# Setup with one wait per load and the first x tiles turned in it, stores that outlive the self block, and the experts' first layer in three fp32r terms

**Profiler page.** One profiled execution on the slowest core, in us unless ns is written; L12 is line 12 of the kernel. 1 busy time (PEld: TensorE's weight loads), 2 busy tenths in 40 slices (PEclk: granted clock), 3 DMA queues, 4 the chain that ended last, 5 costly groups with the idle time before them and its releaser, 6 DMA issues. The chain is left out here.

```text
span 971.3 us, 16518 instructions
## 1 busy us (share of the span) xinstructions
PE 827.4 (85%) x5488; PEld 503.2 (52%) x5488; DVE 640.9 (66%) x1078; ACT 456.0 (47%) x629; POOL 519.0 (53%) x360
## 2 busy tenths in 40 slices
PE   3768898986699999999999999999999985199930
PEld 3545565654455555555555555655565343077830
DVE  1666878776468878887888788878888457112216
ACT  1454566553446564656565555555565322033210
POOL 4121222110277777777787778686868607525432
PEclk9988999997899999999999999999999997599975
DMA  6990231213601110111011100111010011214304
GB/s 203 259 209 2 58 98 48 77 48 98 191 1 55 55 54 6 48 54 54 17 37 54 54 29 25 54 54 37 17 54 32 1 45 51 65 50 131 97 27 125
DMA packets 78394, 64.89 MB, mean 67 GB/s; under 512 B 5138, under 2 KB 66506, under 8 KB 78232
## 3 DMA queue, kind: packets, MB, share of 16 engines
q1 hardware_dynamic: 72632, 57.28, 20.6%
q0 software_dynamic: 3040, 6.11, 2.0%
q10 hardware_dynamic: 2688, 1.05, 0.5%
HBM read 35.59 MB, written 28.33 MB: 66 GB/s over the span
## 5 line engine op out<-in xcount | busy, mean ns | idle before, releaser
L1217 POOL TENSOR_TENSOR psum<-psum,probsx 128x1024 f32<-128x1024 f32 (+1 forms) x128 | 313.5, 2449 | 11.1
L395 DVE TENSOR_REDUCE halves<-mx 128x2 f32<-128x668 f32 x256 | 212.5, 851 | 72.3 <-PE mx L361 69.3
L1347 ACT ACTIVATE probsx<-sc 128x1024 f32<-128x1024 f32 x192 | 196.1, 1024 | 64.7 <-PE sc L1272 55.6
L1292 PE MATMUL sc<-probsx,v 128*64 128x512 f32 x640 | 154.7, 604 | 2.1 <-ACT probsx L1347 1.1
L1217 POOL TENSOR_TENSOR psum<-probsx 128x1024 f32<-128x1024 f32 x32 | 76.8, 2398 | 110.8 <-ACT probsx L1347 110.8
L1385 DVE RECIPROCAL rdenx<-denx 128x512 f32<-128x512 f32 x32 | 107.3, 3353 | 28.5 <-ACT denx L1357 28.5
L509 POOL TENSOR_SCALAR_AFFINE_SELECT probs<-probs 128x256 f32<-128x256 f32 x64 | 25.4, 410 | 138.7 <-ACT probs L888 138.7
L361 PE MATMUL mx<-ks,qs 64*128 64x334 f32 x512 | 83.7, 341 | 7.4 <-ACTq L237 7.4
L1292 PEld LDWEIGHTS sc<-probsx,v 128*64 128x64 f32 x640 | 39.2, 136 | 94.9 <-issue 69.6
L1266 PE MATMUL sc<-qs,ks 64*128 64x512 f32 x384 | 86.2, 442 | 0.4 <-ACT probsx L1347 0.4
L1270 PE MATMUL sc<-qs,ks 64*128 64x512 f32 x384 | 76.9, 392 | 0.0
(11 more groups left out here) (232 smaller groups left out, 1424.2 us busy)
## 6 DMA issues: line engine op xcount, KB each, us to landing
v<-vals SPq DMA_DIRECT2D x32, 384.0 KB, 3.4
vals<-vout SPq DMA_DIRECT2D x20, 512.0 KB, 3.3
w<-wpair SPq DMA_DIRECT2D x30, 256.0 KB, 4.0
xslots<-empty SPq DMA_DIRECT2D x16, 325.0 KB, 9.3
xe<-xslots SPq DMA_DIRECT2D x8, 325.0 KB, 3.2
yrows<-zero SPq DMA_DIRECT2D x4, 512.0 KB, 5.7
vals<-zero SPq DMA_DIRECT2D x4, 512.0 KB, 6.7
wf<-in_L_ffn_c_fc SPq DMA_DIRECT2D x8, 256.0 KB
```

The lines of the kernel that those rows point to most:

```text
L395: self.maxed.done(dve.tensor_reduce(self.halves[:, k, t, :], self.mx[k][:, :, 0:HALF], AX_X, ALU.max, negate=True))
L1217: summed.done(pool.tensor_tensor(psum[s][rows, :, :], probs[rows, :, 0, :] if c == 1 else psum[s][rows, :, :], probs[rows, :, c, :], ALU.add))
L1292: last = pe.matmul(o_ps[head[h], :], v[s][:, c, head[h]], probs[:, h, c, :], start=(c == 0), stop=(c == FULL - 1))
L1347: expd.done(act.activation(probs[rows, :, c, :], sc[c % 2][rows, :, :], ACT.Exp, scale=CROSS_SCALE))
```

**Starting point.**

| what | value |
|---|---|
| median of three runs | 974.57 us |
| profiled execution, its own time | 973.08 us |
| its span in the profile | 971.3 us |
| TensorE busy (matmul) | 827.4 us, 85% |
| VectorE busy | 640.9 us, 66% |
| GpSimd busy | 519.0 us, 53% |
| ScalarE busy | 456.0 us, 47% |

**Computes.**

```python
# x (4, 512, 128), ctx_1024 (4, 154, 128), all fp32
x = _layernorm(x + _L0_attn_ref(x, wq, wk_down, wv_down, wk_up, wv_up, wo))   # 8 heads, causal
x = _layernorm(x + _L0_xattn_ref(ctx_1024, x, ...))                           # 16 heads, 666 keys
x = _layernorm(x + _L0_ffn_ref(x, w_g, c_fc, c_proj))

# in the self attention the weights are independent of x:
k = einsum('bkhl,ld->bkhd', (x @ wk_down), wk_up);  v = einsum('bkhl,ld->bkhd', (x @ wv_down), wv_up)
# in the experts, 640 rows each:
h = gelu(einsum('ecd,edf->ecf', exp_batches, c_fc))      # the first layer, 128 -> 512
exp_out = einsum('ecf,efd->ecd', h, c_proj)              # the second layer, 512 -> 128
```

**Change tried.** Setup: the six loads get four semaphores and wo goes last; the identity is built first; transposes of x's first tiles, and their high and low parts, move from the self block into setup (class `Turned`), and setup now uses the memory banks of the later blocks (the allocation of `mx` and `sc` moves ahead of it). Self to cross: the tiles x1 and vout, and their semaphores, live longer; the waits for the stores move from the end of the self block to SyncE's first turns in the cross block. Experts: wf and xeT are split by VectorE into high and low fp32r parts, the first layer takes three products, `hT` and the tiles of the combine stage lie in the space of `oall`. Cut to its core:

```diff
-        pq = [m.pb(f"pq{k}", [P, 4, P]) for k in range(2)]
-        pu = m.pb("pu", [P, 2, DL])
-        pa = m.pb("pa", [P, HS, DL])
-        pv = m.pb("pv", [P, KVS, D])
+        mx, sc = C["mx"], C["sc"]
+        pq = [sc[0][:, k, :].rearrange("p (h d) -> p h d", d=P) for k in range(2)]
+        pu = sc[1][:, 0, 0:2 * DL].rearrange("p (a l) -> p a l", a=2)
+        pv = sc[1][:, 1, 0:KVS * D].rearrange("p (g d) -> p g d", d=D)
+        pa = mx[1][:, 0, 0:HS * DL].rearrange("p (h l) -> p h l", l=DL)
+        first = C["first"]
         loaded = C["loaded"]
-        loaded_self = m.sem("loaded_self")
+        wq_in, up_in, down_in, wo_in = (m.sem(n) for n in ("wq_in", "up_in", "down_in", "wo_in"))
         consts = m.sem("consts")
         turned = m.sem("turned")
         copied = m.sem("copied")
         high = m.sem("high")
+        down_high = m.sem("down_high")
...
-            sp.dma_start(wq[:], I["wq"]).then_inc(loaded_self, 16)
-            sp.dma_start(wku[:], I["wk_up"]).then_inc(loaded_self, 16)
-            sp.dma_start(wvu[:], I["wv_up"]).then_inc(loaded_self, 16)
-            sp.dma_start(wo[:], I["wo"].rearrange("(h p) n -> p h n", p=P)).then_inc(loaded_self, 16)
-            sp.dma_start(wkd[:], I["wk_down"]).then_inc(loaded_self, 16)
-            sp.dma_start(C["wvd"][:], I["wv_down"]).then_inc(loaded_self, 16)
+            sp.dma_start(wq[:], I["wq"]).then_inc(wq_in, 16)
+            sp.dma_start(wku[:], I["wk_up"]).then_inc(up_in, 16)
+            sp.dma_start(wvu[:], I["wv_up"]).then_inc(up_in, 16)
+            sp.dma_start(wkd[:], I["wk_down"]).then_inc(down_in, 16)
+            sp.dma_start(C["wvd"][:], I["wv_down"]).then_inc(down_in, 16)
+            sp.dma_start(wo[:], I["wo"].rearrange("(h p) n -> p h n", p=P)).then_inc(wo_in, 16)
...
+            pool.memset(C["ident"][:], 0.0).then_inc(consts, 1)
+            pool.wait_ge(consts, 1)
+
+            pool.affine_select(out=C["ident"][:], in_=C["ident"][:], compare_op=ALU.not_equal, fill=1.0, base=0,
+                               pattern=[[-1, P]], channel_multiplier=1).then_inc(consts, 1)
             pool.memset(zero[:], 0.0).then_inc(consts, 1)
             pool.memset(empty[:, :, 0:D + 1], 0.0).then_inc(consts, 1)
             pool.memset(empty[:, :, D + 1:ROW], 1.0).then_inc(consts, 1)
-            pool.memset(C["ident"][:], 0.0).then_inc(consts, 1)
             pool.memset(C["mask"][:], 0.0).then_inc(consts, 1)
             pool.memset(C["ones"][:], 1.0).then_inc(consts, 1)
             pool.memset(C["upper"][:], 0.0).then_inc(consts, 1)
             pool.iota(C["expert_u"][:], pattern=[[1, E]], base=0, channel_multiplier=0).then_inc(consts, 1)
-            pool.wait_ge(consts, 8)
-
-            pool.affine_select(out=C["ident"][:], in_=C["ident"][:], compare_op=ALU.not_equal, fill=1.0, base=0,
-                               pattern=[[-1, P]], channel_multiplier=1).then_inc(consts, 1)
+            pool.wait_ge(consts, 9)
...
-            pe.wait_ge(consts, 11)
-            pe.wait_ge(loaded_self, 16 * 6)
+            pe.wait_ge(consts, 2)
+            pe.wait_ge(wq_in, 16)
             for h in range(HS):
                 t = pe.transpose(pq[h // 4][:, h % 4, :], wq[:, h * D:(h + 1) * D], C["ident"][:])
                 if h % 4 == 3:
                     t.then_inc(turned, 1)
+            pe.wait_ge(up_in, 32)
             pe.transpose(pu[:, 0, :], wku[:], C["ident"][0:DL, 0:DL])
             pe.transpose(pu[:, 1, :], wvu[:], C["ident"][0:DL, 0:DL]).then_inc(turned, 1)
+            first.turn(pe, C["xs"], C["ident"])
             pe.wait_ge(copied, 3)
             for h in range(HS):
                 t = pe.matmul(pa[:, h, :], wqT[:, h, :], upT[:, 0, :], start=True, stop=True)
             t.then_inc(combined, 1)
+            pe.wait_ge(wo_in, 16)
...
+            first.low(dve)
+            dve.wait_ge(down_in, 32)
+            for c in range(4):
+                dve.wait_ge(down_high, 1 + c)
+                dve.tensor_tensor(C["wk_lo"][:, :, c * DL:(c + 1) * DL], wkd[:].rearrange("p (g l) -> p g l", l=DL),
+                                  f(C["wk_hi"][:, :, c * DL:(c + 1) * DL]), ALU.subtract).then_inc(low, 1)
             dve.wait_ge(combined, 1)
-            dve.wait_ge(loaded_self, 16 * 6)
             for c in range(2):
                 dve.wait_ge(high, 2)
                 dve.tensor_tensor(twice(C["aq_lo"], c), pa[:], f(twice(C["aq_hi"], c)), ALU.subtract).then_inc(low, 1)
-            for c in range(4):
-                dve.wait_ge(high, 3 + c)
-                dve.tensor_tensor(C["wk_lo"][:, :, c * DL:(c + 1) * DL], wkd[:].rearrange("p (g l) -> p g l", l=DL),
-                                  f(C["wk_hi"][:, :, c * DL:(c + 1) * DL]), ALU.subtract).then_inc(low, 1)
...
+            act.wait_ge(down_in, 32)
+            for c in range(4):
+                act.activation(C["wk_hi"][:, :, c * DL:(c + 1) * DL],
+                               wkd[:].rearrange("p (g l) -> p g l", l=DL), ACT.Copy).then_inc(down_high, 1)
+            first.high(act)
...
+class Turned:
+
+
+    def __init__(self, m, x_in):
+        self.x_in = x_in
+        self.xT = m.sb("xT", [P, T])
+        self.hi, self.lo = m.split("xTs", [P, T])
+        self.turned = Count(m.sem("x_turned"), 1, 0)
+        self.high_done = Count(m.sem("x_high"), 1, 0)
+        self.low_done = Count(m.sem("x_low"), 1, 0)
+        self.kept = Count(m.sem("x_kept"), 1, 0)
+
+    def turn(self, pe, xs, ident, b=0):
+        pe.wait_ge(self.x_in, 16 * b + 16)
+        for t in range(NT):
+            last = pe.transpose(self.ps[:, t * P:(t + 1) * P], xs[:, t, :], ident[:])
+        self.turned.done(last)
+
+    def high(self, act, b=0):
+        self.turned.now(act, b, 1)
+        self.high_done.done(act.activation(self.hi[:], self.ps, ACT.Copy))
+
+    def low(self, dve, b=0):
+        self.high_done.now(dve, b, 1)
+        self.low_done.done(dve.tensor_tensor(self.lo[:], self.ps, f(self.hi[:]), ALU.subtract))
+        self.kept.done(dve.tensor_copy(self.xT[:], self.ps))
...
-                                 ).then_inc(v_kept[n % VOUTS], 16)
+                                 ).then_inc(tail_kept[min(b, 1)], 16)
             x1_done.now(sp, B - 1, NT)
             sp.dma_start(C["x1all"][:, B - 1, :, :], x1[:]).then_inc(x1_kept.sem, 16)
-
-            sp.wait_ge(stored, 16 * SETUP_STORES)
-            x1_kept.now(sp, B - 1, 16)
-            for k in range(VOUTS):
-                sp.wait_ge(v_kept[k], 16 * (len(range(k, B * FULL, VOUTS)) + (2 * B if k == n % VOUTS else 0)))
...
-            turn_x(0)
...
+                    if first:
+                        for k in range(VOUTS):
+                            sp.wait_ge(C["v_kept"][k], 16 * len(range(k, B * FULL, VOUTS)))
+                        sp.wait_ge(C["tail_kept"][0], 32)
                     for x in range(2):
                         sp.dma_start(v[x][:].rearrange("p k c -> p (k c)"),
                                      C["vals"].rearrange("b s p k c -> (b s) p (k c)")[bass.ds(j - 1 + x, 1)]
                                      .rearrange("s p c -> p (s c)")).then_inc(v_in[x], 16)
+                    if first:
+                        sp.wait_ge(C["tail_kept"][1], 32 * (B - 1))
+                        sp.wait_ge(C["x1_kept"], 16 * B)
...
-        xeT = [m.sb(f"xeT{s}", [P, CAP]) for s in range(2)]
-        hT = m.sb("hT", [P, FC, CAP])
+        xeT_hi, xeT_lo = zip(*(m.split(f"xeT{s}", [P, CAP]) for s in range(2)))
+        wf_hi, wf_lo = zip(*(m.split(f"wf{s}", [P, FF]) for s in range(2)))
+        hT = C["oall"][:, 5 * TILES * D // T:5 * TILES * D // T + FC * CAP // T, :].rearrange("p a n -> p (a n)").rearrange("p (c n) -> p c n", c=FC)
...
+                wf_low.before(sp, e, 1, 2)
...
+                xe_low.now(pe, e, 2)
+                wf_low.now(pe, e, 1)
                 for c in range(FC):
                     act_done.now(pe, e, c - 1) if c >= 2 else act_done.before(pe, e, FC - 1 + c)
                     for k in range(2):
-                        ins = pe.matmul(ps_h[c % 2][:, k, 0:N2], wf[s][:, c * P:(c + 1) * P], xeT[s][:, k * N2:(k + 1) * N2],
-                                        start=True, stop=True)
+                        out, cols, rows = ps_h[c % 2][:, k, 0:N2], slice(c * P, (c + 1) * P), slice(k * N2, (k + 1) * N2)
+                        pe.matmul(out, wf_hi[s][:, cols], xeT_hi[s][:, rows], start=True, stop=False)
+                        pe.matmul(out, wf_hi[s][:, cols], xeT_lo[s][:, rows], start=False, stop=False)
+                        ins = pe.matmul(out, wf_lo[s][:, cols], xeT_hi[s][:, rows], start=False, stop=True)
...
+            def rows(e, s, i):
+                dve.wait_ge(w_in[s], 32 * (i + 1))
+                h_done.before(dve, e, FC, 2)
+                wf_high.done(dve.tensor_copy(wf_hi[s][:], wf[s][:]))
                 turned.now(dve, e, 1)
-                xeT_done.done(dve.tensor_copy(xeT[s][:, 0:T], ps_x[:, 0, :]))
```

(98 more changed lines are left out.)

**Outcome.** Change in run time: -1.1%.

The changed kernel takes 963.06 us, the median of four runs (962.56 to 963.68), against 974.56 us for the kernel before on the same chip (972.34 to 975.36). The ratio is 0.9886 with a 95% interval of 0.9869 to 0.9903: 11.1 us faster, give or take 1.7. The forecast was 964.0 us.

The account below looks back on a forecast made before the run. The prediction saw three places with separate limits: setup's chain behind the last load, store waits at the self block's end, and experts waiting for rows. Its terms -7.5, -2.6 and -0.5 us sum to -10.6 us: 964.0 us, range 960.5 to 968.5.

Parts of the forecast that it names:

- Setup, forecast -7.5 us: Setup, a chain behind the last load: begun earlier, with x turned in its gaps, it was counted to save 7.5 us.
- the earlier start: Setup: TensorE's first work needs only wq and the identity, so the chain can begin 5.8 us earlier.
- the turning: Start of the self block: the 2.57 us of turning x before the first keys move into gaps of setup.
- the four transposes: Setup: the transposes of x, 1.09 us, now stand in front of the weight products.
- The self block keeps it: Self block: a chain of products and reductions behind setup, which should keep the 7.5 us gained there.
- Stores that outlive the block, forecast -2.6 us, which "stays": Self to cross: cross block starts near 254.5, 2.6 us earlier; kept, since TensorE has hardly an idle gap there.
- the 0.7 assumed: Self to cross: some 0.7 us for the change of block after the last store's issue ends at 253.8.
- Experts, forecast -0.5 us: Experts' first layer: shorter matmuls only lengthen the wait for the next rows; the last expert alone gains; -0.5 us counted.
- pay openly: First expert: VectorE's four more passes per expert should just fit beside the second layer, but here their time shows.
- The other side: Experts: splits hold up each of seven experts by 2 us, +14 us, sum 978 us; slower by over 0.2%: chance 0.03.

**Why the prediction was right.**

The forecast was 964.0 us (960.5 to 968.5), 10.6 us faster, as a sum of three terms; measured were 963.06 us and 11.1 us by the ratio. The main cause of the gain is the setup: TensorE begins its products when wq has landed, at 5.08 us instead of 10.84, and the x tiles are turned in a gap of that block. With the setup part alone the kernel took 965.66 us, a ratio to the kernel before of 0.9917, 8.1 us of the 11.1. That the sum came within 1 us of the time is in part luck: by the traces setup brought 0.6 us more than forecast, the stores 1.6 less and the experts 1.2 more, and these errors cancel. Term by term:

- **Setup, forecast -7.5 us.** The mechanism is right, the size 0.6 us small: the first keys start at 15.28 instead of 23.42, 8.14 us earlier. The prediction's own items (5.8 for the earlier start, 2.57 for the turning, less 1.09 for the four transposes) make 7.3 and not 7.5. The traces give 5.76 for the start and 2.57 for the turning. The four transposes cost 0.27 and not their whole 1.09 us, since between the small transposes and the weight products TensorE had been waiting for VectorE's copies anyway: from the start of the last small transpose to the first weight product it was 0.85 us, now 1.12. Two items were not seen and about cancel. VectorE's low part of wk no longer stands in front of the last copy, which gives 0.6 us; SyncE's issue of `wg` ends at 14.05 and now closes the block 0.5 us after the last copy, which costs 0.66 by the time from that copy to the next block's first matmul (1.08 before, 1.74 after). The last 0.15 us is that the weight products ran a little faster. Two runs test the two main items: with TensorE made to wait for all six loads again, the keys came 4.3 us later and the time rose by 5.2 us, give or take 2.7; with the x tiles turned in the self block again, the keys came 1.86 us later, and the time did not settle it (962.75 us).
- **The self block keeps it.** Right. Its length in eight traces is 225.4 to 227.2 us, with or without an earlier start. The 1.6 us by which it is longer after the change than before (227.2 against 225.6) is not the change's: the kernel with the setup part alone has 226.0, and two kernels whose setup and self block do the same work as before have 225.8 and 226.9. What makes these lengths differ stays open. The granted clock is low at different places: in the changed kernel the products that start at 32.9 us take 0.63 us each, in the kernel before the same ones, at 39.8 us, 0.39. But its mean over the block is 0.92 in the longest and in the shortest of the eight alike.
- **Stores that outlive the block, forecast -2.6 us, which "stays".** The step that missed. The first cross matmul follows the last store's issue after 1.9 instead of 3.8 us: the gain is 1.9 us, because the change of block took 1.4 us from the end of the issue (247.23 to 248.65) and not the 0.7 assumed. No run shows 0.7: the change behind setup took 1.08 us in the kernel before, from the last copy's end (19.77) to 20.85. And it doesn't all stay: TensorE enters the cross block at the low clock and reaches the full one 5.0 to 6.2 us after its start where the waits are gone, against 3.1 to 3.4 us where they stand. The cross block is 0.6 to 1.2 us longer for it in five kernels of five, and the same score products are already 0.7 to 1.3 us late a few us after its start. Some 1.0 us is left by the traces up to the end of the cross block; done alone, the part measured 2.1 us with an interval from 0.6 to 3.7.
- **Experts, forecast -0.5 us.** The mechanism is right, the size small. The first layers of the second to seventh expert are 2.7 us shorter together (27.3 to 24.6), and TensorE's waits for the rows behind them 2.5 us longer (4.1 to 6.6): the loop runs through scaling, load, transposes and second layer, 10.3 us a turn before and 10.2 after. A fourth product for each tile, 9.3 us of matmuls, cost 2.3 us by the ratios, give or take 3; in the trace it lies in the first and the last expert (3.2 us), and the turns between are not longer. The part gains more than 0.5 us: experts and combine take 122.0 to 123.3 us in the four kernels that have it in three terms, 123.7 to 124.9 in the three that don't, about 1.7 us. 0.6 of that is the last expert, which waits for no rows. The other 1.1 is in the six turns, of which the prediction expected nothing: 59.7 to 61.1 us with the part, 61.2 to 61.8 without, 0.2 a turn, a cause not isolated. The first expert did not pay openly, as the prediction had it: VectorE's splits delay its first layer by 1.5 us (transposes to first product 3.90 instead of 2.40 us), but at the low clock the layer itself takes 5.5 instead of 7.2 us, and it comes out 0.2 us ahead, by the means of all kernels even. In total time the part alone was not resolved: 972.05 us, ratio 0.9992 (0.9977 to 1.0007).
- **The other side, 2 us lost per expert to the splits,** did not happen: they end at 882.1, 0.9 us before the second layer's output is taken up at 883.0. Even with a fourth product they fit.

The traces add up: -8.1 (setup), -1.0 (stores), -1.7 (experts) is -10.8 us, each by the mean over the kernels that have the part. The three parts measured alone add up to 8.1 + 2.1 + 0.8 = 11.0 us, each give or take 1.5 to 2.6. The two profiled executions alone differ, stretch by stretch, by -8.1 (first keys), +1.6 (self), -1.9 (block change), +1.2 (cross), -1.2 (close) and -1.6 (experts and combine), -10.1 with unrounded figures: self and close move them as much as a part of the change does, and in close it is the clock. Its first 16 us in the kernel before, and then after: us, PE busy (matmuls), granted clock, DMA share, GB/s.

```profile
...
777.13:793.13 16.00, 13.83 (x43) 0.89 0.22 68
...
```

```profile
...
769.88:785.88 16.00, 13.83 (x47) 1.00 0.23 68
...
```

At a clock of 0.89 TensorE gets through 43 matmuls in this time, at 1.00 through 47; the first batch of 16 products with `wout` takes 8.73 us in the kernel before and 7.03 after, 1.7 us less. The stage was 67.4 to 70.9 us long in eight kernels in which its instructions are the same, and its granted clock goes with it: 0.75 in the four of 67.4 to 68.1 us, 0.73 to 0.74 in the three of 69.2 to 69.8, 0.71 in the one of 70.9. All four of the first group have their stores outlive the self block and all three of the second wait for them; but the one of 70.9 us doesn't wait either, so whether the stores' part has a share in this is open, and with it 1 to 2 us of what that part is worth.

The Trainium skill, "TensorE: Matmul & The Clock Gate", section "Part 1: The HAM clock gate", says that the array's default state is the throttled one and that activity releases it, and that the point of transition varies from run to run. The traces agree: TensorE starts the cross block, after 5.5 to 7.5 us of idle time, with products of 512 columns 0.43 us apart and goes over to 0.23 us, and the place of the change varies, from 5.0 to 6.2 us after the start in the five kernels whose stores outlive the block. The longer low stretch in these five, 2 to 3 us more than in the three with the longer idle time before it, is steadier than such a variation; why it is so stays open, since no run here isolates it.

**What to carry to other kernels.**

In a kernel of blocks that all engines leave together, look at what ends each block: a wait for the last load where the first would do, a store that nobody there reads, a DMA issue that sits in its queue. Here the earlier start of setup was kept whole: the self block behind it took 225.4 to 227.2 us with it and without. A faster engine inside a loop that waits for a load gains little in the turns that wait: of 2.7 us saved in six turns the waits took back 2.5. Put extra work there to see how large the wait is. And take the time from the start of a block to the full clock into the sum: of the 1.9 us by which the cross block came earlier, 0.6 to 1.2 were lost again in its low-clock stretch. Price each change of block from the trace too; here it was 1.1 to 1.4 us.

**What the runs showed of the hardware.**

- The issue of one 4 KB load (`wg`) held SyncE for 6.8 to 8.0 us in all eight traces, behind `xall`, 1 MB in rows of 512 bytes, and 2.8 MB of other loads; the six loads at the head of the same queue took 0.4 to 0.6 us each to issue. Which of what lies ahead holds it, no run isolates. Before, it was hidden in a setup of 20 us; after, it ends the block.
- Blocks whose instructions are the same vary by 1.8 us in 226 us and by 3.5 us in 69. In the second the mean granted clock goes with the length (0.75 to 0.71), in the first it does not. Effects under 2 us are seen in the traces at their place, not in the total time.
- After an idle time of 7.4 to 7.5 us TensorE reached the full clock 3.1 to 3.4 us after the first matmul of the cross block, in three traces; after 5.5 to 5.6 us of idle time, 5.0 to 6.2 us after it, in five. A shorter idle time was followed by a longer stretch at the low clock.
- Three fp32r products of 320 columns start 0.147 us apart at the full clock, 0.44 us for a tile; the fp32 product took 0.56 us a tile, waits within it counted (4.47 us for eight), and the three terms 0.49 (3.95 us, likewise).
